# Second linear layer token-major from x1 and joined with the score layer; loop unrolled; the layer norm's output made by VectorE

**Trace summary.** The page is one execution under the profiler, slowest core; times in us unless marked ns, Lnnn a source line. Parts: engine busy times, 40 slices in busy tenths (PEclk is TensorE's granted clock), DMA queues, the critical chain, the costliest instruction groups (busy, mean ns, idle before and its releaser), DMA issues.

```text
span 101.8 us, 1998 instructions
## 1 busy us (share of the span) xinstructions
PE 85.2 (84%) x468; PEld 69.9 (69%) x468; DVE 79.3 (78%) x317; ACT 37.5 (37%) x111; POOL 36.9 (36%) x58
## 2 busy tenths in 40 slices
PE   4939929999999999989996999899879747986940
PEld 3627629986877889878875898787668624864620
DVE  0003745449799999999999999999999899498980
ACT  0500342304531456247504763455346523901400
POOL 7220010000240030773193309713921392288570
PEclk9999995569999999999999999999999999999998
DMA  2583443352623764088606850884356018602014
GB/s 47 119 302 100 103 103 103 103 181 77 170 59 94 221 226 121 0 232 267 184 19 238 245 168 12 282 255 125 92 177 195 0 77 241 177 21 110 0 52 155
DMA packets 7642, 13.88 MB, mean 136 GB/s; under 512 B 1106, under 2 KB 1746, under 8 KB 7634
## 3 DMA queue, kind: packets, MB, share of 16 engines
q1 hardware_dynamic: 6048, 11.56, 37.7%
q10 hardware_dynamic: 1586, 2.23, 7.0%
HBM read 11.69 MB, written 2.10 MB: 135 GB/s over the span
## 4 chain that ended last, share of the span: by engine, by line
DVE 38%; PE 33%; SPq 10%; issue 9%; DMA 3%; POOL 2%; ACT 1%; POOLq 1%; DVEq 1%
SPq L286 8%; DVE x_fm L653 6%; PE ps_du L459 5%; PE ps_t L402 5%; DVE x3bu L669 4%; DVE dkey L603 4%; PE ps_pl L437 4%; PE ps_l L383 3%; DVE x_fm L661 3%; DVE nmasked L609 3%; PE ps_x L393 3%; DMA w_third<-w_dram 3%; DVE y_tm L677 2%; DVE nbmax_o L600 2%; PE ps_x L469 2%
## 5 line engine op out<-in xcount | busy, mean ns | idle before, releaser
L1010 POOL TENSOR_TENSOR scaled<-n_tm,rows_sb 128x512 f32<-128x512 f32 x6 | 7.6, 1271 | 19.9 <-ACT n_tm L894 19.9
L383 PE MATMUL ps_l<-x_fm,w_sb 128*128 128x256 f32 x44 | 11.4, 383 | 1.8 <-DMA w_sb<-w_dram 1.7
L459 PE MATMUL ps_du<-x_fm,w_sb 128*128 128x256 f32 x32 | 9.1, 404 | 4.2 <-DVE x_fm L661 4.2
L568 DVE SCALAR_TENSOR_TENSOR x_fm<-ps_l,w_sb,x_fm 128x256 f32<-128x256 f32 x11 | 5.2, 475 | 8.3 <-PE ps_l L383 8.3
L997 POOL TENSOR_TENSOR rstd<-veps,half_neg 128x2 f32<-128x2 f32 x8 | 5.8, 724 | 15.6 <-DVE veps L695 15.5
L991 POOL COPY mask_b<-masks 128x132 f32 x8 | 2.4, 296 | 21.9 <-DVE nmax L609 18.3
L383 PEld LDWEIGHTS ps_l<-x_fm,w_sb 128*128 128x128 f32 x44 | 7.9, 190 | 3.5 <-issue 2.7
L448 PE MATMUL ps_pl<-x_fm,w_sb 128*128 128x256 f32 x32 | 9.7, 386 | 0.1
L1004 POOL TENSOR_TENSOR x3b<-x_tm,rows_sb 128x512 f32<-128x512 f32 x7 | 8.9, 1272 | 2.0 <-ACT x_tm L887 2.0
L448 PE MATMUL ps_x<-x_fm,w_sb 128*128 128x256 f32 x32 | 9.5, 379 | 0.0
L459 PEld LDWEIGHTS ps_du<-x_fm,w_sb 128*128 128x128 f32 x32 | 5.2, 188 | 5.8 <-issue 3.4
(11 more groups left out here) (111 smaller groups left out, 206.0 us busy)
## 6 DMA issues: line engine op xcount, KB each, us to landing
w_sb<-w_dram SPq DMA_DIRECT2D x15, 257.0 KB, 3.1
rows_sb<-rows_dram SPq DMA_DIRECT2D x7, 384.0 KB, 3.7
w_sb<-w_dram SPq DMA_DIRECT2D x8, 256.5 KB, 3.0
x_fm<-xT_dram ACTq DMA_DIRECT2D x7, 256.0 KB, 3.4
out_dram<-out_tm SPq DMA_DIRECT2D x6, 256.0 KB, 3.3
out_dram<-out_tm SPq DMA_DIRECT2D x4, 128.0 KB, 1.8
rows_last<-rows_dram SPq DMA_DIRECT2D x1, 384.0 KB, 4.6
w_third<-w_dram SPq DMA_DIRECT2D x1, 257.0 KB, 2.6
```

The lines of the kernel that those rows point to most:

```text
L383: mm = nc.tensor.matmul(banks[m], w0b[:, k * DIM + m * P:k * DIM + (m + 1) * P], x0[:, k, :], start=(k == 0), stop=(k == CH - 1))
L459: mm = nc.tensor.matmul(down, w3_sb[p][:, k * BOT:(k + 1) * BOT], x3_fm[p][:, k, :], start=(k == 0), stop=(k == CH - 1))
L1010: nc.gpsimd.tensor_tensor(scaled[p][:, :, :], n_tm[p][:, :, :], row_of(rows_sb[p], G), ALU.mult).then_inc(scaled_ready, 1)
```

**Starting point.**

| what | before |
|---|---|
| median of 3 runs, us | 102.07 (100.86 to 103.28) |
| span of the profiled execution, us | 101.8 |
| instructions | 1998 |
| TensorE busy, us | 85.2 (84%) |
| VectorE busy, us | 79.3 (78%) |
| ScalarE busy, us | 37.5 (37%) |
| GpSimd busy, us | 36.9 (36%) |
| bytes moved | 13.88 MB, mean 136 GB/s |
| chain that ended last | VectorE 38%, TensorE 33%, SyncE's queue 10%, issue 9% |

**Task.**

```python
x = x + (x @ W0[i0] + b0[i0])                       # first layer
score = tanh(x @ W1 + b1) @ v                       # one score for each token
p = softmax(where(mask[type], score[None, :], -1e30))
x = x + (p @ x) / count                             # pooling over the tokens of the batch
x = x + (x @ W2[i2].T + b2[i2])                     # second layer
z = relu(x @ Wd[i3] + bd[i3])                       # adapter: 256 -> 128 -> 256
y = x + z @ Wu[i3] + bu[i3]
x = x + (y - mean(y)) * rsqrt(var(y) + 1e-5) * g[i3] + b[i3]
```

**Change tried.** v = x1 (W2^T + 1) is made token-major from x1, before the pooling, in one 320-wide product with the scores' W1, so that pooling v gives x3 at once. GpSimd adds the identity to W2. The bias bu is put into x3 with b2, and a further column of x3 takes its part out of the down projection again. The adapter's up projection is accumulated onto the transposed x3 in PSUM, and VectorE reads it there. g and b - bu go through a small table in DRAM. All eight batches have their own weight buffers, every load is on SyncE's queue, and the loops are unrolled: step b works on batches b, b-1 and b-2. The first lines below are of before, the rest of after.

```diff
-            def x1_to_tm(X):            # TensorE: 4 transposes
-            def score_layer(X):         # TensorE: 4 matmuls, 64 columns
-            def l2(X, banks):           # TensorE: 4 matmuls, 256 columns
-            def x2_half(X, m, ...):     # VectorE: 2 passes 128x128
-            def x3_half(X, m, ...):     # VectorE: 1 pass 128x256
-            def up_residual(X):         # VectorE: x3bu, 128x512
-            def y_block(X, s, ...):     # VectorE: y_tm, 128x256
-            def y_shift(X):             # VectorE: nmean
-            def y_normalise(X):         # ScalarE: n_tm, 2 passes 128x256
-            def scale_n(X):             # GpSimd: scaled, 128x512
-            def output(X):              # GpSimd: out_tm, 128x512
...
+            def token_block(b, s):
+                if s == 0:
+                    pe.wait_ge(w2_ready, all_of(b))
+                    pe.wait_ge(x1_ready, all_of(b, CH))
+                    if b > 0:
+                        pe.wait_ge(vtm_ready, all_of(b - 1))
+                for k in range(CH):
+                    mm = nc.tensor.matmul(ps_v[:, s * 512:s * 512 + V_COLS], x1_fm[b][:, k, s * P:(s + 1) * P],
+                                          wt_sb[b][:, k * V_COLS:(k + 1) * V_COLS], start=(k == 0), stop=(k == CH - 1))
+                mm.then_inc(v_done, 1)
...
+            for b in range(BATCHES + 2):          # TensorE
+                A, B, C = b < BATCHES, 0 <= b - 1 < BATCHES, 0 <= b - 2
+                if A:
+                    token_block(b, 0)
+                if C:
+                    pool(b - 2)
+                if A:
+                    token_block(b, 1)
+                if C:
+                    adapter_down(b - 2)
+                if B:
+                    key_sum_rows(b - 1)
+                if C:
+                    x3_to_tm(b - 2)
+                if b + 1 < BATCHES:
+                    l0(b + 1)
+                if C:
+                    adapter_up(b - 2)
+                if A:
+                    score_rows(b)
+                if B:
+                    transpose_probs(b - 1)
...
+            def x3_half(b, m):
...
+                for j in range(TB):
+                    nc.vector.tensor_scalar(spread[b][:, m, j * P:(j + 1) * P], pw_t[b][:, TB + j, 0:P], pooled[m][:, 1 - j, P:P + 1],
+                                            shift[b][:, m:m + 1], ALU.mult, ALU.add).then_inc(spread_ready, 1)
+                dve.wait_ge(spread_ready, TB * CH * b + TB * (m + 1))
+                nc.vector.tensor_tensor(x3_fm[b][:, m, 0:SEQ].rearrange("p (j n) -> p j n", j=TB), pooled[m][:, :, 0:P],
+                                        spread[b][:, m, :].rearrange("p (j n) -> p j n", j=TB), ALU.add).then_inc(x3fm_ready, 1)
...
+            def y_centred(b):
+                for t in range(TB):
+                    nc.vector.scalar_tensor_tensor(centred[b][:, t, :], ps_y[:, t * DIM:(t + 1) * DIM], meanvar[b][:, t, 0:1],
+                                                   gc_sb[b][:, 0:DIM], ALU.subtract, ALU.mult).then_inc(centred_ready, 1)
+            def output(b):
...
+                for t in range(TB):
+                    nc.vector.scalar_tensor_tensor(out_tm[b][:, t, :], centred[b][:, t, :], rstd[b][:, t:t + 1], x3c[b][:, t, :],
+                                                   ALU.mult, ALU.add).then_inc(out_ready, 1)
...
+            for b in range(BATCHES + 2):          # VectorE
...
+                if A:
+                    score_bias(b)
+                if C:
+                    bottleneck_bias(b - 2)
+                if A:
+                    score_sums(b)
+                if B:
+                    row_sums(b - 1)
+                    normalise_probs(b - 1)
+                if b + 1 < BATCHES:
+                    x1(b + 1)
+                if C:
+                    y_stats(b - 2)
+                    y_mean_var(b - 2)
+                    dve.wait_ge(gc_in[b - 2], 16)
+                    y_centred(b - 2)
+                if A:
+                    block_maxima(b)
+                    row_maxima(b, 0)
+                    row_maxima(b, 1)
+                if B:
+                    x3_half(b - 1, 0)
+                    x3_half(b - 1, 1)
+                if C:
+                    output(b - 2)
...
+            def add_identity(b):                  # GpSimd
+                pool.wait_ge(w2_in[b], 16)
+                blocks = wt_sb[b][:, 0:CH * DIAG].rearrange("p (k n) -> p k n", k=CH)[:, :, 0:P]
+                nc.gpsimd.tensor_tensor(blocks, blocks, ident[:, :].rearrange("p (o n) -> p o n", o=1).to_broadcast([P, CH, P]),
+                                        ALU.add).then_inc(w2_ready, 1)
+            def output_residual(b):               # GpSimd: x3c, 2 passes 128x256
...
+            first = sp.value_load(ids[0:1, 0:1], min_val=0, max_val=w0.shape[0] - 1)     # SyncE
+            load_w0(0, first)
+            sp.wait_ge(ids_in, 16)
+            i0 = rows_of(ids_sb, 0, 1, BATCHES, w0.shape[0], SP_ENGINE)
+            load_w0(1, i0[0])
+            i2 = rows_of(ids_sb, 2, 0, BATCHES, w2.shape[0], SP_ENGINE)
+            load_w2(0, i2[0])
+            load_w0(2, i0[1])
+            load_x(2)
+            load_w2(1, i2[1])
```

More of the change, by code:

```diff
@@ L45 @@
 NTYPES = 3
+NPROFILES = 8
 ROW = CH * DIM
 W0_COLS = ROW + CH
[L48 to L51, removed]
+V_COLS = DIM + ATT
+B2 = CH * V_COLS
+W2_COLS = B2 + CH
+WD = W2_COLS
+WU = WD + CH * BOT
+BD = WU + DIM
+BU = BD + 1
+W3_COLS = CH * BOT + DIM + 1 + CH
+WT_COLS = W2_COLS + W3_COLS
+DIAG = V_COLS + P
 MASK_COLS = P + 2 * TB
+FLAG, RCOUNT = P, P + TB
 MASKED = 1e30
@@ L63, in sb, with each, bank @@
             return ctx.enter_context(nc.sbuf_tensor(name, shape, dt))
[L65 to L69, removed]
+        def each(name, shape, n=BATCHES):
+            made = [sb(f"{name}{i}", shape) for i in range(n)]
+            return [made[b % n] for b in range(BATCHES)]
+        def bank(name, n=1):
+            return ctx.enter_context(nc.psum_tensor(name, [P, 512 * n], F32))
         def sem(name):
@@ L173, in build @@
-        w3_in = [sem(f"w3_in{i}") for i in range(2)]
-        stored = [sem(f"stored{i}") for i in range(2)]
+        table = sb("table", [NPROFILES, 3 * DIM])
+        table_dram = nc.dram_tensor("table_dram", (NPROFILES, 2 * DIM), F32, kind="Internal").ap()
+        x0_fm = each("x0_fm", [P, CH, SEQ])
+        w0_sb = each("w0_sb", [P, W0_COLS])
+        wt_sb = each("wt_sb", [P, WT_COLS])
+        gc_sb = each("gc_sb", [P, 2 * DIM])
+        mask_b = each("mask_b", [P, MASK_COLS])
+        x1_fm = each("x1_fm", [P, CH, SEQ], 2)
@@ new lines, in build @@
+        stats = each("stats", [P, TB, 6])
+        meanvar = each("meanvar", [P, TB, 2])
+        veps = each("veps", [P, TB])
+        rstd = each("rstd", [P, TB])
+        out_tm = each("out_tm", [P, TB, DIM], 3)
+        centred = each("centred", [P, TB, DIM], 2)
+        ps_l0 = bank("ps_l0")
+        ps_v = bank("ps_v", 2)
+        ps_sd = bank("ps_sd")
+        ps_t = bank("ps_t")
+        ps_p = [bank("ps_p0"), bank("ps_p1")]
+        ps_y = bank("ps_y")
+        l0_half = [ps_l0[:, m * SEQ:(m + 1) * SEQ] for m in range(CH)]
@@ new lines, in build @@
+        v_blocks = ps_v[:, :].rearrange("p (s n) -> p s n", s=TB)
+        att = v_blocks[:, :, V_COLS:V_COLS + ATT]
+        scores = ps_sd[:, 0:SEQ]
+        down = ps_sd[:, 0:SEQ + 1]
+        pooled = [x[:, 0:TB * (P + 1)].rearrange("p (j n) -> p j n", j=TB) for x in ps_p]
+        key_sums = ps_p[0][:, TB * (P + 1):TB * (P + 1) + TB]
+        ids_in = sem("ids_in")
+        b1_in = sem("b1_in")
+        v_in = sem("v_in")
+        rows_in = sem("rows_in")
+        x0_in = [sem(f"x0_in{b}") for b in range(BATCHES)]
@@ L236, in build @@
         out_ready = sem("out_ready")
[L238 to L254, removed]
@@ L273, in in_step, with all_of, rows_of @@
-        def in_step(q, r):
-            return [batch(q, r - s) for s in range(STAGES)] + [batch(q, r + 1)]
-        HEAD = [batch(0, b) for b in range(3)]
-        TAIL = [batch(0, b) for b in range(BATCHES - 3, BATCHES)]
+        def all_of(b, per_batch=1):
+            return (b + 1) * per_batch
+        def rows_of(table, field, first, last, n, engine):
+            _, values = nc.values_load_multi_w_load_instructions(table[0:1, field * BATCHES + first:field * BATCHES + last],
+                                                                 engines=engine, min_val=0, max_val=n - 1)
+            return values
@@ new lines, in _ @@
+            load_w3(0, i3[0])
+            load_w2(2, i2[2])
+            load_w0(3, i0[2])
+            load_x(3)
+            load_w3(1, i3[1])
+            load_w2(3, i2[3])
+            sp.wait_ge(table_ready, 1)
+            sp.dma_start(table_dram[:, :], table[:, 0:2 * DIM]).then_inc(table_out, 16)
+            for b in range(4, BATCHES):
+                load_w0(b, i0[b - 1])
+                load_x(b)
+                load_w2(b, i2[b])
+                load_w3(b - 2, i3[b - 2])
```

(125 more changed lines are left out.)

892 lines of the change are left out of this document (231 added, 661 removed).

**Estimate beforehand.** The prediction took VectorE and TensorE, both full in the middle, as the bound. From 102.1 us it took 5.3 us for seven shorter periods and 0.5 us for the tail: about 96.3 us, range 91.0 to 101.5 us.

**Outcome.** The kernel now needs 7.9% more time.

The changed kernel took 110.37 us (median of 4 runs, 109.05 to 111.0) against 102.31 us before: ratio 1.079, 95% interval 1.062 to 1.097. It is slower by 8 us; 96.3 us was forecast.

A forecast was written before the change was run, and what follows sets the result against it.

The forecast's parts named there:

- The middle is bound by VectorE and TensorE, both over 9.6 of 10 us; the period is 9.65 us.: Between 60 and 70 us VectorE is busy 9.65 and TensorE 9.64 of 10 us; seven batches take 67.6 us.
- VectorE loses 3.9 us a batch and gains 2.7, so the period falls to 8.9 us and seven periods save 5.3 us.: VectorE's passes per batch: difference at best 1.2 us, counted as 0.75 us, so seven periods of 8.9 us save 5.3 us.
- the four spread passes: New VectorE work per batch: four 128x128 multiplications without a PSUM tensor, estimated at 0.2 us each.
- The holds by GpSimd go away with dkey.: GpSimd does less; dkey's 0.56 us for two columns on VectorE suggests that GpSimd's passes hold VectorE up.
- VectorE's work is one closed chain per batch.: VectorE must still finish x3 before the down projection starts, so only 0.75 of at best 1.2 us is counted.
- The start stays where it is.: Start left at 25.5 us: registers load in groups, but the first token-major matmul needs the second layer's weights plus GpSimd's identity.
- The tail saves 0.5 us: End of the run, about 8.7 us: with centring ahead of the reciprocal root it may lose 0.5 us.
- The strongest way to the other side: First batches starve on larger weights, first down projection slips to 32 us, period stays 9.6 us: 107 us; slower's chance 0.11.

**Why the prediction was wrong.**

The change made the kernel 8 us slower, 110.37 us for 102.31 us, where 96.3 us was forecast. The main cause of the slower time lies in the first batch and in the last two steps: TensorE waits there, at the start for weights that come late and at the end for VectorE's x3, and runs at half its pace behind these waits. With the second layer's weights of the first batch asked for first, and with matmuls that nobody reads in TensorE's waits, the changed kernel took 102.92 us, 1.010 times the kernel before (1.006 to 1.015) in place of 1.079: 7.0 of the 8.0 us are these two. The main cause of the missing gain is that VectorE, which sets the period of a batch, got no less to do.

The prediction in its steps:

- *The middle is bound by VectorE and TensorE, both over 9.6 of 10 us; the period is 9.65 us.* The engines were read rightly. The period came from the first record of the first down projection (25.5 us) and the last record of the last one (93.1 us); between first records the seven periods took 66.92 us, of which the first six were 9.92 us each and the seventh 7.39 us. After the change VectorE alone is left, 9.32 of 10 us, with TensorE at 8.48, and the down projection waits for VectorE's last pass on x3.
- *VectorE loses 3.9 us a batch and gains 2.7, so the period falls to 8.9 us and seven periods save 5.3 us.* This is the first step that failed: the first six periods had a mean of 9.79 us, and all seven took 68.43 us, 1.5 us more than before. The passes were priced by their durations, but a row's duration overlaps that of its neighbour, and the distance from one start to the next is what a pass costs. By distances in a period of the trace before (63.59 to 74.03 us) the passes that went away took 5.25 us: x3 0.78, x3bu 0.78, y 0.67, x2 1.06, dkey 1.13, dother 0.58, nmean and a reciprocal 0.25. About 1.4 us of that was no work: dkey and dother have two columns and take 0.16 us each when nothing holds them (on the mean of the eight batches they were held for 0.7 us). The work was 3.85 us. In a period of the trace after (70.00 to 79.76 us) the new passes take 0.78 for out_tm, 0.78 for centred, 1.96 for spread and the additions behind it, and 0.43 for zbias with the wait for ScalarE behind it: 3.95 us. The term most off was the four spread passes, priced at 0.2 us apiece, which no row showed: they took 0.346 us each, and each pair is followed by an addition that must wait for it.
- *The holds by GpSimd go away with dkey.* They moved. In the kernel after, prob_n took 0.59 us on the mean in place of 0.34, since it starts beside GpSimd's x3c, and where its two passes were held for 0.56 us longer the period was 0.57 us longer (10.34 for 9.77 us). With x3c put later prob_n was at 0.346 us, veps rose from 0.169 to 0.455 us, and the periods stayed at 9.8 us. The Trainium skill's page "SBUF — State Buffer", section "Who interferes with whom", says that VectorE and GpSimd share one pair of ports under an exclusive lock, for which a VectorE pass with two inputs in SBUF contends with a GpSimd pass that reads SBUF, and a tensor_scalar can. The rows of prob_n and veps agree with this.
- *VectorE's work is one closed chain per batch.* Right, and shown: with the layer norm's output given back to ScalarE and GpSimd the first six periods fell from 9.79 to 8.68 us and the time to 105.31 us, although GpSimd's work doubled. So the half of the change that moved this output to VectorE (1.56 us a batch by distances) ate what the other half had saved.
- *The start stays where it is.* This is the second step that failed. The price of the second layer's weights was seen, and not put into the sum. Registers loaded in groups of seven and eight put the request for these weights at 10.19 us, and the first down projection moved from 25.50 to 29.46 us. With the weights asked for first alone the kernel took 107.88 us, 1.059 times the kernel before.
- *The tail saves 0.5 us; TensorE's clock* was not in the sum at all. That is the third step that failed, and it cost most: with TensorE kept busy alone the kernel took 104.98 us, 1.030 times the kernel before, and the last period took 8.20 us. About 1 us between those two traces lies in shorter holds of prob_n and not in the clock. Without the added matmuls the first layer and the first token-major product ran at about half pace, the granted clock was 0.50, 1.2 GHz, between 90 and 95 us, and the last period took 9.71 us for 7.39 before. The clock fell between 88 and 89 us, right after TensorE had waited 2.07 us for x3 in the step that has no new batch. The same added matmuls in the kernel before were worth 0.8 us (101.14 against 101.97 us), so most of the loss belongs to the change. That less work on TensorE and fewer batches at once made its waits longer is how I read it; it was not tried by itself. The Trainium skill's page "TensorE: Matmul & The Clock Gate", section "What's actually happening", has a gate that passes only some of the clock's pulses, by how busy TensorE has been recently, and half of them when it has been idle. The trace agrees as far as the fall stands right behind the longest wait of the last steps; with x3c put later the fall came between 89 and 90 us, over 1 us behind the same wait.
- *The strongest way to the other side*, first batches that starve on the larger weights until 32 us and a period of 9.6 us, 107 us in all, had the right two places: 29.5 us and 9.8 us came. That its sum is near 110.37 us is in part luck, since its start was 2.5 us too long and the clock is not in it. Its chance, 0.11 for slower by over 2%, was too low.

Left open: the last 1% between the changed kernel with both edits and the kernel before, and how far the first half of the change would gain with the layer norm's output left where it was and the start mended; these were not tried together. Why the spread passes are no faster than a pass with two tensors was not tried either. The Trainium skill's page "VectorE: DVE Perf Modes", section "Why PSUM operands drop a tier", says that any operand in PSUM keeps an f32 pass at one element per cycle. Spread takes its per-partition factor from PSUM, but no run here put it into SBUF, so that this is the reason is not shown.

**What to carry to other kernels.**

Price passes of a full engine by the distance from one start to the next, and take out of a pass what is only a hold by another engine: that part comes back at whichever pass next stands beside it. When a rewrite makes the first product need another weight, or takes work from TensorE, redo the first and the last steps as their own sums: what is asked for in which order, and how long TensorE waits. Here 7.0 of 8.0 us lay there, while the six periods together gave 0.8 us. Matmuls that nobody reads, put into the waits, are a quick way to see what the clock costs.

**What the runs showed of the hardware that was not expected.**

- TensorE ran at half its pace in the first batch, 8 records of the first layer in 3.75 us against 1.96 us with four more matmuls ahead of it, while the granted clock of the profile read 1.00 in both. It had waited 2.11 us after 3.78 us of matmuls; in the kernel before it had waited 1.67 us and ran at full pace. With the second layer's weights asked for first, such slow rows (4.02 us for the first token-major matmuls) stood at a granted clock of 0.50. So in the start of the profile after the durations, and not the granted clock, show the pace.
- Loading a group of registers from SBUF held SyncE's queue for about 3 us: a pair of requests with eight loads behind it ended at 7.40 us, and the next request came at 10.19 us. The seven loads, and the wait for the list of indices ahead of them, stand between the two requests of that pair, which took 4.41 us.
- A VectorE pass over two columns (dkey) took 0.16 us free and up to 1.24 us; the one at 71.67 us took 1.21 us beside a GpSimd pass of 128x512 from 71.60 us (1.26 us).
